# Where the next unit's maxima stand in a two-pass attention kernel

## The edit

The eight max tiles of the next unit stood at one a step (tile 1 at step 2 on TensorE, so two there). Now a table says which stand in a step: tile 0 at step 0, none at step 1, tiles 1 and 2 at step 2, 3 and 4 at step 3, 5 and 6 at step 4, 7 at step 5. The last tile of a step's entry is put between the high and the low matmuls of the values tile, the one ahead of it before the values tile. VectorE reduces the last tile of an entry after the low part of the step, where it reduced it ahead of the low part before. It splits the maxima at the end of step 6, not at the beginning of the next unit.

```diff
+    MAXES = ((0,), (), (1, 2), (3, 4), (5, 6), (7,), (), ())
+    SPLIT_AT = 6
...
# VectorE
                     if not (first and b == 0):
-                        split_max(u, b)
                         low_part(u, -1)
...
                     for t in range(NT):
                         if more:
-                            find_max(u + 1, (b + 1) % B, t)
+                            for m in MAXES[t][:-1]:
+                                find_max(u + 1, (b + 1) % B, m)
                         if t != POOL_TILE and t < NT - 1:
                             low_part(u, t)
+                        if more:
+                            for m in MAXES[t][-1:]:
+                                find_max(u + 1, (b + 1) % B, m)
+                            if t == SPLIT_AT:
+                                split_max(u + 1, (b + 1) % B)
...
# TensorE
-                    next_max(0)
+                    for m in MAXES[0]:
+                        next_max(m)
                     for t in range(1, NT):
                         score_pairs(u, b, t, first and b == 0)
                         score_rest(u, b, t)
-                        if t == LAG:
-                            next_max(1)
+                        for m in MAXES[t][:-1]:
+                            next_max(m)
                         if t == LAG and not more:
                             project_out(1, range(H - 1))
                         if t >= LAG:
-                            pv_tile(u, b, t - LAG, lambda: next_max(t))
+                            pv_tile(u, b, t - LAG, lambda: [next_max(m) for m in MAXES[t][-1:]])
```

## What the kernel has to compute

```python
# x (2, 1024, 256), ctx (2, 64, 256)
x = x + cross_attention(layernorm(x), ctx)          # one head, 64 keys
s = sigmoid(n @ Ws)                                  # n = layernorm(x), 8 heads
vals, idx = top_k(s, 3)                              # gates: 3 of 8 heads a token
scores = zeros_like(s).at[bi, ti, idx].set(vals)
q, k, v = ...                                        # n @ Wq, n @ Wkv, heads of 64
attn = softmax(einsum('bhid,bhjd->bhij', q * 64 ** -0.5, k))
out = einsum('bhij,bhjd->bhid', attn, v)
x = x + einsum('bhte,bth->bte', out @ Wo + bo, scores)
```

## Baseline

| what | value |
|---|---|
| time, median of 3 runs | 617.41 us (615.12 to 620.05) |
| span of the profiled execution (its own time is not given apart) | 612.1 us |
| PE (TensorE) busy | 537.6 us, 88% |
| DVE (VectorE) busy | 445.1 us, 73% |
| ACT (ScalarE) busy | 340.9 us, 56% |
| POOL (GpSimd) busy | 260.5 us, 43% |
| mean granted TensorE clock | 0.978 of full speed |
| the chain that ended last, by engine | PE 49%, DVE 25%, issue 10%, DMA 7%, ACT 6%, POOL 1% |

### Its profile

One profiled execution on the slowest core, in us unless ns is written; L12 is line 12 of the kernel. 1 busy time (PEld: TensorE's weight loads), 2 busy tenths in 40 slices (PEclk: granted clock), 3 DMA queues, 4 the chain that ended last, 5 costly groups with the idle time before them and its releaser, 6 DMA issues.

```text
span 612.1 us, 7368 instructions
## 1 busy us (share of the span) xinstructions
PE 537.6 (88%) x2363; PEld 368.3 (60%) x2363; DVE 445.1 (73%) x487; ACT 340.9 (56%) x384; POOL 260.5 (43%) x177
## 2 busy tenths in 40 slices
PE   3995998799898989898989899988989897979897
PEld 3684775566565656465656555555656564647597
DVE  4867475767787878787878787878787787793442
ACT  2537531658484747475757565665657484746600
POOL 1512122333546544645455464627372727170800
PEclk9997999899999999999999999999999999888999
DMA  7000465741616060606152524334342525710315
GB/s 243 10 0 2 118 178 143 254 95 46 154 28 156 18 164 18 155 23 158 35 138 56 125 68 104 89 92 99 74 103 71 127 65 130 181 35 2 103 42 166
DMA packets 31290, 59.17 MB, mean 97 GB/s; under 512 B 11619, under 2 KB 18310, under 8 KB 30854
## 3 DMA queue, kind: packets, MB, share of 16 engines
q1 hardware_dynamic: 27718, 46.85, 29.2%
q0 software_dynamic: 3552, 12.06, 8.5%
HBM read 16.49 MB, written 8.65 MB: 41 GB/s over the span
## 4 chain that ended last, share of the span: by engine, by line
PE 49%; DVE 25%; issue 10%; DMA 7%; ACT 6%; POOL 1%; SPq 1%; DVEq 0%; ACTq 0%; POOLq 0%
DVE prob_lo L894 9%; DVE row_max L823 7%; PE psM L1086 6%; PE psO L1205 6%; PE psM L1078 6%; PE psS L1188 6%; PE psO L1211 6%; PE psS L1179 5%; PE psO L1216 5%; DVE max_parts L831 2%; ACT prob_hi L718 2%; ACT prob L714 2%; DVE xn L759 2%; PE psS L1225 1%; PE psM L1049 1%
## 5 line engine op out<-in xcount | busy, mean ns | idle before, releaser
L894 DVE TENSOR_TENSOR prob_lo<-prob,prob_hi 128x1024 fp32r<-128x1024 f32 x112 | 185.1, 1652 | 14.6 <-ACT prob_hi L718 14.4
L823 DVE TENSOR_REDUCE row_max<-psM 128x1 f32<-128x1024 f32 x128 | 156.0, 1218 | 53.6 <-PE psM L1086 53.3
L714 ACT ACTIVATE prob<-psS 128x1024 f32<-128x1024 f32 x128 | 131.4, 1027 | 69.5 <-PE psS L1188 64.9
L718 ACT CAST prob_hi<-prob 128x1024 fp32r<-128x1024 f32 x128 | 134.4, 1050 | 6.3
L1205 PE MATMUL psO<-prob_hi,v_st 128*66 128x512 f32 x256 | 83.0, 406 | 27.4 <-DVE prob_lo L894 25.6
L531 POOL TENSOR_TENSOR prob_lo<-prob,prob_hi 128x1024 fp32r<-128x1024 f32 x16 | 38.5, 2407 | 125.9 <-ACT prob_hi L718 125.9
L1086 PE MATMUL psM<-kk,qq 128*128 128x512 f32 x256 | 85.9, 417 | 6.8 <-DVE row_max L823 4.2
L1188 PE MATMUL psS<-qm,k 128*128 128x512 f32 x256 | 81.3, 399 | 2.4 <-DMA qm<-neg_max 2.4
L1216 PE MATMUL psO<-prob_lo,v_st 128*66 128x512 f32 x256 | 81.1, 398 | 0.0
L1179 PE MATMUL psS<-qq,kk 128*128 128x512 f32 x256 | 80.5, 396 | 0.4 <-issue 0.4
L1211 PE MATMUL psO<-prob_hi,v_st 128*64 128x512 f32 x256 | 80.7, 397 | 0.0
(11 more groups left out here) (183 smaller groups left out, 675.5 us busy)
## 6 DMA issues: line engine op xcount, KB each, us to landing
kk<-qk_hi SPq DMA_DIRECT2D x32, 256.0 KB, 3.6
qq<-qk_hi SPq DMA_DIRECT2D x16, 256.0 KB, 4.5
qq<-qk_lo SPq DMA_DIRECT2D x16, 256.0 KB, 4.8
k<-qk_lo SPq DMA_DIRECT2D x16, 256.0 KB, 3.3
qm<-qk_hi SPq DMA_DIRECT2D x16, 256.0 KB, 3.9
v_d<-xnT POOLq DMA_DIRECT2D x8, 512.0 KB, 3.9
v_raw<-v_d SPq DMA_DIRECT2D x16, 256.0 KB, 3.6
wide<-weight_d SPq DMA_DIRECT2D x15, 256.0 KB, 3.4
```

What stands on the lines that cost most here:

```text
L714: act.activation(prob[:, t % 2, :], psS[:, t % 2, :], ACT.Exp, scale=SCALE).then_inc(exp_done, 1)
L718: act.copy(prob_hi[:, t % NPH, :], prob[:, t % 2, :]).then_inc(hi_done, 1)
L823: dve.reduce_max(row_max[:, b, t:t + 1], psM[:, :], AX.X).then_inc(max_found, 1)
L894: dve.tensor_tensor(prob_lo[:, t % 2, :], prob[:, t % 2, :], prob_hi[:, t % NPH, :], ALU.subtract).then_inc(lo_done, 1)
```

## Forecast, written ahead of the run

TensorE bounds the middle of a unit (2.74 us a step); the change makes a ring: two steps cost 6.1 us, step 2 1.8, the tail returns 2.5, so 5.4 us a unit, 15 units, 81 us: 698 us (662 to 730).

## Measured

The edit cost 19.1% of the run time.

The changed kernel takes 735.75 us (median; 734.68 to 736.88), the kernel before 618.73 us beside it. The ratio is 1.191, with a 95% interval of 1.184 to 1.198: 117 us slower. The forecast of 698 us (662 to 730) had the direction and too small a size.

A forecast was written before the change was run, and what follows sets the result against it.

The forecast's parts named there:

- closed ring: Steps 3 and 4: low part, maximum, max tile, maximum, max tile, last matmul pair wait in turn, 5.8 us instead of 2.74.
- the two steps: Steps 3 and 4, with two max tiles each, cost 6.1 us a unit together.
- 1.8 us for step 2: At step 2, where half of the ring stands, a unit loses about 1.8 us.
- the tail gives 2.5 us a unit back: From GpSimd's start on tile 4 to the transpose of the maxima, 12.1 us before, fewer maxima save 2.5 us.
- the other end: The tail stays nearly as long, since low parts and GpSimd's work alternate there, against up to 3.5 us shorter.

## Afterwards

### Why the prediction was right in direction and too small

**The direction, and its cause: right.** The forecast was that two max tiles in a step, with the maximum behind the low part on VectorE, make a closed ring with the single psM buffer. That is the main cause of the 117 us. A step with two max tiles took 5.76 us in place of 2.74, at the full clock, with both engines idle for a third of it. With a third buffer for the low part, which opens the ring at one link, those steps fell to 4.33 and 4.50 us and the time from 735.75 to 675.97 us. Of that gain about two thirds come from these steps (2.7 of 3.8 us in a unit in the middle); the rest comes from GpSimd, which the third buffer lets begin its low part earlier.

**The ring's size: right.** The forecast was 5.8 us a step, 6.1 us for the two steps and 1.8 us for step 2. Measured in a unit in the middle: from the scores of step 3 to those of step 5 it is 11.53 us (309.61 to 321.14) against 5.48 (292.06 to 297.54), 6.05 more; from max tile 0 to the scores of step 3 it is 7.35 against 5.79, 1.6 more.

**Both halves are needed for the whole loss, but each is enough for most of it.** With two max tiles in a step and the maxima ahead of the low part on VectorE the kernel took 701.89 us (1.140 of before); with the maxima behind the low part and TensorE's max tiles where they stood before 711.84 us (1.154); both together 1.191. The halves aren't cleanly apart: in both the maximum of tile 1 came behind the low part of tile 1, and the stretch from max tile 0 to the scores of step 3 was 1.9 us longer than before (7.75 and 7.68 against 5.79). In the steps with two max tiles they add up to more than their sum: 1.56 us a step by packing, 0.97 by the order, 3.02 by both.

**The step that failed: the tail gives 2.5 us a unit back.** The forecast took the maxima that leave the end of a unit for time on the way to the turned maxima, up to 3.5 us. It had named the other end as well ("or nearly as long", since low parts and GpSimd's work alternate there) and put in 2.5. The maxima weren't on that way. From GpSimd's low part to the turn it took 12.0 us after and 12.1 before. GpSimd was on it: from the start of its low part to the end of its difference it took 11.65 us after and 11.73 before, and VectorE's split ended 0.04 and 0.03 us behind that, in both kernels 0.33 us ahead of the turn. That GpSimd holds this stretch is shown by cutting GpSimd's two products and its difference to 16 columns: the tail falls to 8.60 us in the changed kernel and to 9.00 in the kernel before. VectorE gets no further than GpSimd lets it: a low part ends about 1.1 us behind the GpSimd operation that was running when it began (327.22 against 326.14 us), and the split ends with GpSimd's difference, 2.34 us long beside it and 0.17 us with the cut. And with the cut the two kernels differ by 0.4 us only (0.9 counted from the scores of step 5), so the 2.5 us weren't merely hidden by GpSimd; they weren't there. In both kernels with the cut TensorE is busy for all of this stretch, 9.00 and 8.60 us, so its own work sets it then.

The Trainium skill, in "SBUF — State Buffer", Who interferes with whom, states that a VectorE instruction with two SBUF inputs, or in a two-port mode, and a GpSimd instruction that reads SBUF shut each other out for their whole length, and that a reduction never does. The traces agree: the low part took 2.73 us beside GpSimd and 1.23 alone, the maxima 1.21 to 1.23 throughout. Whether the split, which has one SBUF input, ran in a two-port mode no run here shows.

**A term that the sum lacked: the clock.** TensorE's idle time ahead of the last values tile grew to 1.99 us in this unit, and from 0.9 us behind its end (331.80 to 335.20 us) the granted clock was 0.50 to 0.55, for nearly all of the 3.4 us the lower of its two levels (1.2 GHz of 2.4), where the same stretch before had 1.00. Over the 15 units the projection's matmuls were busy 58.5 us in place of 51.2, about 0.5 us a unit. The ring doesn't come from it: its steps in this unit ran at 1.00.

The sum of the forecast, 1.8 + 6.1 - 2.5 = 5.4 us a unit and 81 us, had to be about 1.6 + 6.05 - 0.55 + 0.3 = 7.4 us in this unit (from the scores of step 5 to the turn it is 12.27 against 12.82 us, from the turn to max tile 0 it is 5.95 against 5.65). The average over all units is 7.85 us, for 15 units 118 us, since others are longer than this one's 37.10 us: the unit that began at 182.96 us took 39.13, its first 7.04 us with a granted clock of 0.62. The forecast without its 2.5 us would have been 7.9 us a unit, close to that average; that is in part luck, since 0.55 us less at the end and the time lost to the clock stand against each other in it.

**The earlier split does nothing, as far as the code tells.** It was not run by itself: between step 6 and the next unit VectorE has nothing else to do, so low part 6, split, low part 7 follow each other in the changed kernel as they would with the split at its old place. It then ends when GpSimd's difference does.

### What to carry to other kernels

Before work is packed closer in a software pipeline, follow the waits round: one buffer between two engines, two uses of it in a step, and an operation ahead of the use that waits for the step before make a ring whose length is the sum of its members, however idle both engines are. Where an engine waits in order, the place of an instruction can matter as much as the number of instructions: with either half of this change (and the move of one maximum that both share) the kernel lost over 80 us, and no instruction was added. And time that leaves a stretch is worth something only if it was on that stretch's path: look for what ends the last wait there first, here GpSimd.

### What the runs showed of the hardware that was not expected

A VectorE operation on 8 columns was recorded with 2.34 us beside a GpSimd operation and with 0.17 us without one, so a share of VectorE's recorded busy time is waiting. With the three operations cut, a low part of the same stretch took 1.23 us in place of 2.73. And the granted clock fell to its lower level after a stretch of 4.62 us (326.25 to 330.87) in which TensorE was busy 2.63 us, while the ring's steps, busy 3.76 of 5.76 us, kept the full clock.
